# One shared tile for the context rows of two batches in a cross-attention and mixture-of-experts kernel

**Profile.** How to read it: one execution, slowest core, us unless ns; L and a number is a source line. 1 busy time by engine, 2 the same in 40 slices (tenths; PEclk the granted TensorE clock), 3 DMA queues, 4 the chain that set the end, 5 groups by cost and what they waited for, 6 DMA issues and landing times.

```text
span 816.0 us, 13063 instructions
## 1 busy us (share of the span) xinstructions
PE 796.0 (98%) x4368; PEld 486.3 (60%) x4369; DVE 500.2 (61%) x925; ACT 343.7 (42%) x647; POOL 342.4 (42%) x252
## 2 busy tenths in 40 slices
PE   8999999999999999999999989999999999999987
PEld 4444355554555555455544547756558999999544
DVE  4887867777786878687776845647113333333334
ACT  3555456655655666566555321121112333333110
POOL 2100045868695876858596133203560000000563
PEclk9999999999999999999999999999999999999998
DMA  3105700000101010000020102781522223232343
GB/s 117 40 26 186 234 1 1 2 27 1 29 1 27 1 27 1 8 21 1 27 65 27 27 27 77 227 268 67 181 96 64 92 90 91 90 95 71 94 132 98
DMA packets 52838, 56.27 MB, mean 69 GB/s; under 512 B 9258, under 2 KB 47796, under 8 KB 52788
## 3 DMA queue, kind: packets, MB, share of 16 engines
q1 hardware_dynamic: 49556, 47.10, 18.5%
q0 software_dynamic: 3072, 8.39, 3.1%
q10 hardware_dynamic: 160, 0.14, 0.1%
HBM read 36.86 MB, written 18.67 MB: 68 GB/s over the span
## 4 chain that ended last, share of the span: by engine, by line
PE 88%; issue 6%; DVE 2%; ACT 2%; POOL 1%; DMA 0%; POOLq 0%; ACTq 0%; DVEq 0%
PE bank L1150 13%; PE bank L965 12%; PE bank L990 11%; PE bank L836 11%; PE bank L1215 10%; PE bank L1165 7%; PE bank L924 6%; PE bank L1224 5%; PE bank L970 4%; PE bank L1058 2%; PE bank L908 2%; ACT prob L1331 1%; PE bank L1205 1%; PE bank L985 1%; PE bank L1001 1%
## 5 line engine op out<-in xcount | busy, mean ns | idle before, releaser
L1331 ACT ACTIVATE prob<-bank,zero 128x512 f32<-128x512 f32 x256 | 161.2, 685 | 77.1 <-PE bank L970 74.8
L1549 DVE TENSOR_REDUCE mx<-bank 128x1 f32<-128x512 f32 x256 | 164.3, 686 | 43.4 <-PE bank L924 42.1
L723 POOL TENSOR_TENSOR acc<-acc,prob 128x1024 f32<-128x1024 f32 (+1 forms) x67 | 166.8, 2490 | 9.6
L990 PE MATMUL bank<-prob,vn 128*64 128x512 f32 x512 | 121.1, 602 | 0.0
L1150 PE MATMUL bank<-xfT,w12s 128*128 128x512 f32 x256 | 116.0, 598 | 0.8 <-ACT xfT L1392 0.8
L798 POOL DMA_INDIRECT slot_result<-slot_results,posi x32 | 30.8, 962 | 165.2 <-DMA slot_results<-yo 148.1
L1215 PE MATMUL bank<-xsT,w_slot 128*128 128x128 f32 x752 | 91.9, 275 | 1.0 <-ACT xsT L1426 1.0
L1215 PEld LDWEIGHTS bank<-xsT,w_slot 128*128 128x128 f32 x752 | 89.2, 191 | 6.0 <-ACT xsT L1426 1.6
L715 POOL TENSOR_TENSOR acc<-prob 128x1024 f32<-128x1024 f32 x16 | 41.4, 2587 | 121.5 <-ACT prob L1331 102.4
L1150 PEld LDWEIGHTS bank<-xfT,w12s 128*128 128x128 f32 x256 | 49.1, 193 | 50.8 <-issue 49.2
L1416 ACT ACTIVATE hidden_units<-bank 128x512 f32<-128x512 f32 x32 | 19.0, 597 | 135.4 <-PE bank L1150 123.4
(11 more groups left out here) (177 smaller groups left out, 1117.9 us busy)
## 6 DMA issues: line engine op xcount, KB each, us to landing
w12r<-in_L_ffn_routed_w SPq DMA_DIRECT2D x32, 256.0 KB
slot_rows<-zrow SPq DMA_DIRECT2D x47, 128.0 KB, 1.9
xsl<-slot_rows SPq DMA_DIRECT2D x47, 128.0 KB, 2.0
slot_results<-yo SPq DMA_DIRECT2D x47, 128.0 KB, 1.7
w3r<-in_L_ffn_routed_w SPq DMA_DIRECT2D x16, 256.0 KB
rec<-row_sum_reciprocals SPq DMA_DIRECT2D x30, 128.0 KB, 2.9
xin<-in_x SPq DMA_DIRECT2D x16, 128.0 KB, 2.1
w12s<-in_L_ffn_shared_w SPq DMA_DIRECT2D x2, 1024.0 KB, 7.1
```

What stands on the lines that cost most here:

```text
L723: g.tensor_tensor(acc[rows, c, :, :], acc[rows, c, :, :], prob[rows, n % PROBS, :, :], ALU.add).then_inc(summed, 1)
L990: last = mm_(o_bank(i, c)[rows, :], vn[:, kt, b, (2 * j + h) * DH:(2 * j + h + 1) * DH], prob[:, n % PROBS, h, :], start=(s == 0), stop=(s ...
L1331: a(prob[rows, held % PROBS, h, :], bank[2 * (n % 2) + h][rows, :], ACT.Exp, bias=bias[rows, :])\
L1549: v.tensor_reduce(mx[:, h, t, c:c + 1], ring_bank(u)[:, :], AX.X, ALU.max).then_inc(ring_used, 1)
```

**Old kernel.**

- time, median of 3 runs: 813.23 us (812.81 to 813.81)
- profiled execution, its own time: 817.73 us
- its span in the profile: 816.0 us
- busy, of the span: TensorE 98%, VectorE 61%, ScalarE 42%, GpSimd 42%
- mean granted TensorE clock: 0.995 of full speed
- chain that ended last: TensorE 88%, issue 6%, VectorE 2%, ScalarE 2%
- the stretch of the change: about 60 to 137 us of the span

**Reference program.**

```python
# x: (2, 1024, 256)   ctx: (2, 64, 256), mask: (2, 64)
# called with x := ctx, latents := layernorm(x)
latents = layer_norm(latents, ln_l_w, ln_l_b)      # 1024 rows per batch
xc      = layer_norm(ctx, ln_x_w, ln_x_b)          # 64 rows per batch
q  = latents @ Wq                                  # 8 heads of 64
kv = concatenate([xc, latents], axis=1) @ Wkv      # 64 + 1024 keys per batch
k, v = split(kv, 2, axis=-1)
q = l2norm(q) * q_scale                            # per head
k = l2norm(k) * k_scale
sim = einsum('bhid,bhjd->bhij', q, k) * 8          # the 64 context keys are masked
attn = softmax(where(mask, sim, -max))
out  = einsum('bhij,bhjd->bhid', attn, v)
x = x + layer_norm(out @ Wo, ...)                  # then the feed-forward block
```

**Patch.** The 64 context rows of batch 0 are loaded into partitions 0 to 63 of one tile and those of batch 1 into partitions 64 to 127. This tile is normalised, turned, scaled and projected to keys and values once; its key lengths are divided out once. ScalarE keeps the values of each batch in that batch's partition half, and two DMAs copy them to the other half of `vn`. Turned per head pair, the tile gives 64 columns of keys for each batch; ScalarE and VectorE read the columns of the batch that they need twice over by a broadcast access pattern and so write both copies of the keys as before. The order of TensorE's list changes with it: round 2 stands behind K_RIGHT, the late value projections begin one or two places earlier, and the last two rounds follow one another without a projection between them.

```diff
-    ring_rounds(0, (0, 2))
+    ring_rounds(0, (0,))
     ring_put("turn", 0, K_RIGHT)
-    ring_rounds(0, (4, 6))
+    ring_rounds(0, (2, 4, 6))
     ring_put("turn", 0, K_CTX)
     ring_rounds(0, (1, 3, 5, 7, LEFT_MASKED))
...
+    def turned_keys(i, g):
+
+        b = i // (PAIRS // B)
+        return ring_bank(ring_at[("turn", i, g)])[:, b * M:(b + 1) * M].unsqueeze(1).to_broadcast([P, P // M, M])
...
-    CTX_BANK = ((None, 3, 7), (None, 2, 0))
+    CTX_BANK = ((None, 3, 7),)
...
-        return TQ + B + t + 1
+        return TQ + 1 + t + 1
...
-                    for r in range(P // M):
-                        sp.dma_start(xin[r * M:(r + 1) * M, b, :], ctx[b, :, :]).then_inc(x_loaded, 16)
+                    sp.dma_start(xin[b * M:(b + 1) * M, 0, :], ctx[b, :, :]).then_inc(x_loaded, 16)
...
+        sp.wait_ge(v_used, TQ + 1)
+        for b, (own, other) in enumerate(((LOW, HIGH), (HIGH, LOW))):
+            sp.dma_start(vn[other, TQ, b, :], vn[own, TQ, b, :]).then_inc(ctx_copied, 16)
...
-            for c in range(B):
+            for c in range(B if t < TQ else 1):
...
-                pe.wait_ge(v_used, late_count(t) - len(LATE_BANKS))
+                pe.wait_ge(v_used, max(TQ + 1, late_count(t) - len(LATE_BANKS)))
...
-            if g == K_CTX and b == 1 and j == 0:
-                pe.wait_ge(k_used, NT + B)
...
+            own = 0 if g == K_CTX else b
             for a in range(n):
-                last = nc.tensor.transpose(dst[:, a * P:(a + 1) * P], src[:, first + a, b, cols], ident[:, :])
+                last = nc.tensor.transpose(dst[:, a * P:(a + 1) * P], src[:, first + a, own, cols], ident[:, :])
...
             if s == BOTH:
+                if i == 0:
+                    pe.wait_ge(ctx_copied, 16 * B)
...
         project(bank[CTX_BANK[0][2]], NT, 0, 2)
         pe.wait_ge(k_used, NT)
         piece_round(0, 0)
-        project(bank[CTX_BANK[1][1]], NT + 1, 1, 1)
+        turn_heads(0, K_RIGHT)
+        project_late(0)
         piece_round(0, 2)
-        turn_heads(0, K_RIGHT)
-        project(bank[CTX_BANK[1][2]], NT + 1, 1, 2)
+        project_late(1)
         piece_round(0, 4)
-        project_late(0)
+        project_late(2)
         piece_round(0, 6)
-        project_late(1)
         pe.wait_ge(k_used, NT + 1)
         turn_heads(0, K_CTX)
+        project_late(3)
         piece_round(0, 1)
-        project_late(2)
+        project_late(4)
         piece_round(0, 3)
-        project_late(3)
+        project_late(5)
         piece_round(0, 5)
-        project_late(4)
+        project_late(6)
         piece_round(0, 7)
-        project_late(5)
         piece_round(0, LEFT_MASKED)
-        project_late(6)
         project_late(7)
...
+                if g == K_CTX:
+                    last = a(k_hi[p][:, cols].rearrange("p (r m) -> p r m", m=M), turned_keys(i, g), ACT.Copy,
+                             scale=qks[:, 1:2])
...
-        keep_v(TQ, 0, bank[CTX_BANK[0][2]], TQ + 1)
-        square(NT + 1, 1, 1)
+        act.wait_ge(v_made, TQ + 1)
+        for b, rows in enumerate((LOW, HIGH)):
+            last = a(vn[rows, TQ, b, :], bank[CTX_BANK[0][2]][rows, :], ACT.Copy)
+        last.then_inc(v_used, 1)
         lengths(NT)
         round_heads(0, K_RIGHT)
-        keep_v(TQ, 1, bank[CTX_BANK[1][2]], TQ + 2)
         keep_late(0)
-        lengths(NT + 1)
         a(spread_rec[:, 0:1], zero[:, :], ACT.Exp)
         keep_late(1)
+        keep_late(2)
         round_heads(0, K_CTX)
-        keep_late(2)
...
         reduce_round(0, 0)
         sum_squares(NT, 0, False, 2 * NT)
-        reduce_round(0, 2)
         divide_qk(TQ, NT, 0, False)
         split_heads(0, K_RIGHT)
+        reduce_round(0, 2)
         reduce_round(0, 4)
-        sum_squares(NT + 1, 1, False, 2 * NT + 1)
         reduce_round(0, 6)
-        divide_qk(TQ, NT + 1, 1, False)
         split_heads(0, K_CTX)
```

More of the change, by code:

```diff
@@ L244, in build @@
     sum_kept, o_kept, sum_spread = sem("sum_kept"), sem("o_kept"), sem("sum_spread")
+    ctx_copied = sem("context_values_copied")
     rec_ready, rec_stored, rec_loaded = sem("rec_ready"), sem("rec_stored"), sem("rec_loaded")
@@ L958, in score_slot @@
                 pe.wait_ge(v_used, late_count(TQ - 2))
-            if n == 1:
-                pe.wait_ge(k_used, NT + B)
             c, kt = (0, s) if s <= BOTH else (1, TQ if s == BOTH + 1 else s - BOTH - 2)
@@ L1254, in affine @@
         def affine(n, c, kind):
-            act.wait_ge(xt_turned, n + 1 if n < B else n + B - c)
+            act.wait_ge(xt_turned, n + 1 if n < B or n == NT else n + B - c)
             if c == 0:
@@ L1293, in _ @@
             square(2 * t + 1, 1, 0)
-            for c in range(B):
+            for c in range(B if t < TQ - 1 else 1):
                 affine(2 * t + 2 + c, c, 1 if t == TQ - 1 else 0)
@@ L1309, in round_heads @@
                 cols = turn_cols(g)
-                last = a(k_hi[p][:, cols], ring_bank(u)[:, 0:cols.stop - cols.start], ACT.Copy, scale=qks[:, 1:2])
+                if g == K_CTX:
+                    last = a(k_hi[p][:, cols].rearrange("p (r m) -> p r m", m=M), turned_keys(i, g), ACT.Copy,
+                             scale=qks[:, 1:2])
+                else:
+                    last = a(k_hi[p][:, cols], ring_bank(u)[:, 0:QC], ACT.Copy, scale=qks[:, 1:2])
             last.then_inc(hi_ready, 1)
@@ L1459, in _, with variances @@
         v = nc.vector
-        def variances(src, ready):
-            for c in range(B):
+        def variances(src, ready, tiles=B):
+            for c in range(tiles):
                 v.bn_stats(st[:, c, :], src(c))
             v.drain()
-            for c in range(B):
+            for c in range(tiles):
                 last = v.bn_aggr(mv[:, c, :], st[:, c, :])
@@ L1469, in variances, with normalise @@
             v.drain()
-        def normalise(dst, src, done):
-            for c in range(B):
+        def normalise(dst, src, done, tiles=B):
+            for c in range(tiles):
                 last = v.tensor_scalar(dst(c), src(c), mv[:, c, 0:1], rs[:, c, :], ALU.subtract, ALU.mult)
@@ L1513, in _ @@
         for t in range(TQ):
-            dve.wait_ge(x_loaded, 32 * (t + 1) + (32 if t == TQ - 1 else 0))
-            variances(xin_, var_ready)
+            tiles = B if t < TQ - 1 else 1
+            dve.wait_ge(x_loaded, 32 * (t + 1))
+            variances(xin_, var_ready, tiles)
             if t:
@@ L1519, in _ @@
             dve.wait_ge(xt_turned, 2 * t + 2)
-            normalise(xn2_, xin_, xnorm_ready)
+            normalise(xn2_, xin_, xnorm_ready, tiles)
             if t:
@@ L1538, in split_heads @@
                 hi, lo, scale = k_hi[p], k_lo[p], qks[:, 1:2]
-            v.scalar_tensor_tensor(lo[:, cols], ring_bank(u)[:, 0:cols.stop - cols.start], scale, hi[:, cols],
-                                   ALU.mult, ALU.subtract).then_inc(ring_used, 1)
+            if g == K_CTX:
+                last = v.scalar_tensor_tensor(lo[:, cols].rearrange("p (r m) -> p r m", m=M), turned_keys(i, g), scale,
+                                              hi[:, cols].rearrange("p (r m) -> p r m", m=M), ALU.mult, ALU.subtract)
+            else:
+                last = v.scalar_tensor_tensor(lo[:, cols], ring_bank(u)[:, 0:QC], scale, hi[:, cols],
+                                              ALU.mult, ALU.subtract)
+            last.then_inc(ring_used, 1)
         def reduce_round(i, r):
```

**Forecast.** TensorE was taken to bound the kernel where the change acts, between 60 and 109 us. Removed work of 3.9 us less waits of 0.85 and 0.6 gives 2.4 us, so 813.23 becomes 810.8 us, range 809.2 to 812.6.

**Effect.** The edit hardly moved the run time (-0.42%).

| | before | after |
|---|---|---|
| time, median | 813.23 us (7 runs, 811.89 to 814.20) | 809.14 us (7 runs, 807.51 to 811.51) |
| ratio to before, 95% interval | | 0.9958 (0.9945 to 0.9971) |
| both measured again later | 812.94 us (17 runs) | 810.47 us (12 runs), ratio 0.9959 (0.9939 to 0.9980) |
| span of the profiled execution | 816.0 us | 808.6 us |
| busy, of the span | TensorE 98%, VectorE 61%, ScalarE 42%, GpSimd 42% | 98%, 62%, 42%, 42% |

The kernel is faster by 0.42%, which of 813.23 is 3.4 us (2.4 to 4.5). The medians differ by 4.1 us, and the median after lies 0.06 us under the low end of the predicted range; the measured ratio, which is not the quotient of the two medians, puts it at 809.8, inside.

The account below looks back on a forecast made before the run.

Parts of the forecast that it names:

- The work that goes: On TensorE's queue, the second context tile's key and value projections and two of four turns go: 3.9 us.
- The masked round's wait: Behind round 7, TensorE stands about 0.85 us until VectorE's first reduction of round 7 frees the banks.
- Round 4's wait: Near the start, VectorE's squares, division and K_RIGHT split precede reducing round 2; TensorE waits another 0.6 us for banks.
- Work off the path: VectorE's fewer squares, divisions and norms lie off the path; no gain was counted for them.
- The two copies of the context values: They leave on the transfer queue and are first used after 109 us, over 20 us later; no cost was counted.
- The other side: Every dense round waits about 0.5 us, eight give back 4 us, copies delay transfers: 814.5 us; chance of slower 0.05.
- From 2.84 us to the end: TensorE-bound stages behind the changed stretch should carry the forecast gain, 2.4 us, to the kernel's end.

Follow-up runs that it names:

- cover given back: The kernel after with one more late value projection, done twice on the same bank, between round 7 and the masked round; 809.81 us, ratio 0.9955.

**Why the prediction was right, and where its sizes were off.**

The prediction was 810.8 us (809.2 to 812.6), 2.4 us faster; measured were 3.4 us faster (2.4 to 4.5). Its mechanism was the one that the traces show; two of its sizes do not follow from the rows that it gives.

**The main cause.** TensorE does two projections and two turns less in a stretch where it has almost no gaps: between the last turn of a normalised tile and the first turn of the maxima it needs 27.50 us instead of 30.34. Of the 3.93 us of work that left, 1.1 came back as waits for VectorE. With the two projections done twice, so that only TensorE's work returned, the stretch took 30.62 us and the kernel 812.22; with VectorE's work for the second tile returned instead, the stretch stayed at 27.51 us and the ratio to the kernel before at 0.994. The gain of the stretch is TensorE's and not VectorE's.

**The work that goes, 3.9 us: right.** 1.91 and 1.81 us for the projections and 0.21 for the turns.

**The masked round's wait, forecast as 0.85 us: right, 0.86, though its working gives less.** Its banks need the first reduction of round 7, which follows directly now. The terms named are 0.54 us until the reduction starts and half of 1.29, less the 0.43 for which the round holds TensorE: 0.76 us and not 0.85. The trace has another 0.1 us between the end of that reduction and the masked round, which no term named, so that the size was met partly by luck. With one more projection between the two rounds the wait was gone and the stretch 1.06 us longer, though that projection holds the queue for 1.91 us.

**Round 4's wait, forecast as 0.6 us: mis-sized, 0.2.** The chain was the right one (squares, division, split, then the reduction of round 2), and TensorE asks when forecast, 5.06 us after round 0 against 5.0. But the banks came free by 5.26 us and not at 5.6. The durations named (0.54 until the first reduction, 1.29, 0.68, 1.1, 0.74 and half of 1.29) add up to 5.0; the 0.6 us up to 5.6 have no row and can only stand for ScalarE's root between squares and division. There VectorE waited 0.28 us in the trace after, which is 0.3 of the 0.4 us. The rest is that durations overlap: 1.29 us of reductions are followed after 1.21 us, a split of 0.74 us after 0.66; the division, 1.18 us from its start to the split's, took 0.08 more than forecast. This is the step that put the forecast 0.4 us short of the 2.84 us in the trace.

**Work off the path is worth nothing: right.** VectorE's statistics, squares and division of the second tile cost nothing before: with them back the stretch stayed at 27.51 us. ScalarE's second root and the loads were not tested by themselves, but the work removed less the two waits already accounts for the stretch (2.87 against 2.84 us). The two copies of the context values were issued at 91.5 and 92.1 us, took at most 10.1 us to land and were first used at 131.5 us.

**The other side, 814.5 us, by waits of 0.5 us before every dense round: did not come.** (Eight such waits against 3.9 us of work make 813.3 us; the 1.2 us up to 814.5 had no row.) Seven late projections of 1.9 us still stand between eight rounds, and only the pair without one waits by more than 0.2 us. But the fear was well aimed. In a kernel with the shared tile but with the list's old order, three rounds near the start stand without a projection between them. TensorE waited 0.8 and 1.1 us within 4 us, its granted clock then fell to the lower of its two levels (1.2 GHz) for about 3.5 us, and the stretch took 30.41 us, no less than before. Of the 2.9 us more than after, 1.2 are waits and 1.7 the clock. So in the traces the stretch gained because the change also moved late projections forward into the places of the removed ones. In the times this is less clear: that kernel took 812.08 us, ratio 0.9972 (0.9948 to 0.9995), and two of its ten executions, its fastest, have a mean granted clock of 1.000. The prediction counted the new order as part of its waits; it named neither the order as what carries the gain nor the clock as what is at stake.

**From 2.84 us to the end.** The gain reaches the head pairs whole: in the trace after, every mark of the first six pairs lies 3.9 to 4.2 us before that of the kernel before, 1.1 of it from a start that scatters. After that the two traces differ by events outside the stretch. The spans are 7.4 us apart, of which 2.84 are the stretch. The trace after loses 3.4 us among the last head pairs to one wait with its consequences and one drop of the clock, shown below. Behind them the trace before loses 5.5 us up to TensorE's last instruction and 1.1 after it; there TensorE waits 2.77 and 2.65 us for VectorE's product of hidden units and has a granted clock of 0.51 from 490.0 to 493.5 us and 0.57 from 797 to 801 us. No run tested whether the change has a part in these events. Whoever had taken 7.4 us for the gain would have been off by more than twice.

Whether all of the 3.4 us is the 2.84 of the stretch stays open: the interval holds both. A mean granted clock of 1.000 was seen in 12 of 19 executions of the kernel after and in 2 of 45 of the kernel before, so fewer drops may add something. The means are 0.9993 and 0.9980; if the difference of 0.0013 was all TensorE's time, it is worth 1.1 us of 812, an estimate. No run tested why the drops are fewer.

**What to carry to other kernels.**

Work on the engine that bounds a stretch is worth its time less the waits that it covered. Before taking it away, list for each instruction what the next one waits for, and move other independent work into the gap: in the traces here the order of the list decided between 2.8 us and nothing. Give every term of a chain its row, sum from start to start, and for a change of a few microseconds compare marks in the traces, since two single spans can differ by more than twice the change for other reasons.

**What the runs showed of the hardware.**

**Drops of the clock right behind short waits.** In the kernel with the shared tile and the list's old order, TensorE waited 0.78 and 1.13 us for VectorE and was busy for 1.98 of 4 us. Then it ran at 0.51 of its clock for 3.5 us, and one projection took 3.61 us instead of 1.91, a loss of 1.7. Two traces of that kernel show it alike. The Trainium skill, "TensorE: Matmul & The Clock Gate", section "Terms", prices time at the lower clock by the share of pulses left out, half of it at the 4/8 state; the trace agrees, 1.7 us of 3.5. A single wait of 1.75 or 1.76 us, of the kind shown next, stands seven times in the eight traces. Three were followed by such a drop, among them those in the two traces of the kernel after (at 358 and 403.5 us); four were not, among them both in the kernel with VectorE's work given back (at 225 and 407 us), where the granted clock stayed at 1.00. So it cannot be counted on either way.

**A tie between VectorE and GpSimd.** The head pairs of the kernel after contain this wait, here on VectorE, GpSimd and TensorE:

```profile
352.65 1.22 DVE L1601 TENSOR_TENSOR tail<-tail,prob 64x1024 f32<-64x1024 f32 x1
353.79 2.88 DVE L1622 TENSOR_TENSOR on<-o_raw,rec 128x512 f32<-128x512 f32 x1
...
353.77 2.36 POOL L724 TENSOR_TENSOR acc<-prob 128x1024 f32<-128x1024 f32 x1 [7.55 <-ACT prob L1341]
...
357.65 0.50 PE L932 MATMUL bank<-k_hi,q_hi 64*128 64x512 f32 x2 [1.75 <-DVE k_lo L1551]
```

In the kernel before, VectorE's product and GpSimd's sum go the other way, here in another pair of heads:

```profile
223.48 0.68 DVE L1606 TENSOR_TENSOR on<-o_raw,rec 128x512 f32<-128x512 f32 x1
...
223.47 2.92 POOL L715 TENSOR_TENSOR acc<-prob 128x1024 f32<-128x1024 f32 x1 [7.58 <-ACT prob L1331]
```

The two instructions start within 0.02 us of each other, right behind a VectorE sum of two tensors. In one outcome GpSimd's sum takes 2.92 instead of 2.36 us, and no wait of TensorE follows. In the other VectorE's product takes 2.88 us instead of 0.68, the split behind it is late, and TensorE waits 1.75 us. The Trainium skill, "SBUF — State Buffer", section "Terms", says that the two engines arbitrate for a shared pair of ports which one holds for a whole instruction while "the loser **fully blocks**"; the trace agrees, 2.88 less 0.68 being 2.2 us, nearly the whole of GpSimd's 2.36. The eight traces show this once each in the kernel after (twice traced), the one with doubled projections and each of the two with the old order, twice in the one with VectorE's work, and not at all in the kernel before and in the one with cover given back. That the change makes it likelier is not shown. Over the length of one pair of heads (44.2 or 44.8 us without it) each case costs 2.2 us, and 3.4 where the clock drops after it.
